# Moving the count, places and dispatch of a routed block into the next block's iteration, with four groups of small matmuls per block in place of five

### What is the reference?

```python
x = x + attn(layernorm(x))     # x: 4 x 2048 x 512, 16 heads of 32
h = layernorm(x)
gate = softmax(h @ Wg)         # 8 experts
top_val, top_idx = top_k(gate, 2)
top_w = top_val / (sum(top_val) + 1e-9)
x = x + sum_k top_w[k] * (h @ We[top_idx[k]])
```

### What was edited?

The count, the places and the dispatch of block r stood in iteration r+1; for the looped blocks they now stand at the head of iteration r+2 on TensorE, VectorE and GpSimd. The count's result goes to a bank of the projections instead of a bank of the scores. Scoring the experts, the gate's exponentials and the choice move towards the end of the iteration, the second normalisation moves behind the softmax sums and the transpose of V, and TensorE's small matmuls are regrouped: products with V come before the first logits, and the second logits follow the second products with V.

```diff
--- before.py
+++ after.py
@@ -283,7 +283,7 @@
     def gate_banks(r):
         if isinstance(r, int) and r >= NB - 2:
             return pr[:, 0, 0:P], pr[:, 1, 0:RK]
-        return flat[:, 0:P], flat[:, BANK:BANK + RK]
+        return flat[:, 0:P], pr[:, 1, 0:RK]
 
 
     id_in = sem("id_in")
@@ -599,17 +599,15 @@
             if projects:
                 evacuate(p, 4)
             exponentials(b, 1)
+            if projects:
+                evacuate(p, 5)
+            upper_a(b, 0)
             if routes:
                 keep_chunk(r, 2)
                 keep_chunk(r, 3)
             if projects:
-                evacuate(p, 5)
-            upper_a(b, 0)
-            if projects:
                 evacuate(p, 6)
             put(b, 1, 0)
-            if routes:
-                gate_exponentials(r)
             put(b, 1, 1)
             put(b, 1, 2)
             if projects:
@@ -619,6 +617,8 @@
             if projects:
                 evacuate(p, 8)
             upper_a(b, 1)
+            if routes:
+                gate_exponentials(r)
             if projects:
                 for o in range(9, OUTS):
                     evacuate(p, o)
@@ -715,12 +715,14 @@
                         xs, bass.IndirectOffsetOnAxis(slot[:, t, k:k + 1], 0), xn2[:, t, :], None).then_inc(listed, 16)
 
         def iteration(b, projects, routes, normalises):
+            if not known(b) or b >= 2 and b < NB:
+                dispatch(b - 2)
             if not (known(b) and b == NB):
                 weights(b, 0)
                 put(b, 0)
                 weights(b, 1)
                 put(b, 1)
-            if routes:
+            if known(b) and b >= NB - 1:
                 dispatch(b - 1)
 
         pool.memset(kdi[:, :, :, :], 0.0).then_inc(k_zero, 1)
@@ -979,6 +981,8 @@
 
         def iteration(b, projects, routes, normalises):
             r, p = b - 1, b + 1
+            if not known(b) or b >= 2:
+                find_places(b - 2)
             if known(b) and b == NB - 1:
                 final_iteration(b, r)
                 return
@@ -997,10 +1001,10 @@
                 split_chunk(p, 3)
             maxima(b, 0)
             shift(b, 0)
+            sums(b, 0)
+            transpose_v(b, 0)
             if routes:
                 apply2(r)
-            sums(b, 0)
-            transpose_v(b, 0)
             transpose_weights(b, 0)
             maxima(b, 1)
             shift(b, 1)
@@ -1011,17 +1015,16 @@
             lower_a(b, 0)
             transpose_weights(b, 1)
             add_bias(b, 1)
-            if routes:
-                score_experts(r)
-                choose(r)
             transpose_v(b, 1)
             add(b, 0, 0)
             add(b, 0, 1)
             statistics2(b, 0)
             statistics2(b, 1)
             if routes:
-                find_places(r)
+                score_experts(r)
             lower_a(b, 1)
+            if routes:
+                choose(r)
             if normalises:
                 apply1(b + 2)
 
@@ -1033,9 +1036,9 @@
             variances2(r)
             maxima(b, 0)
             shift(b, 0)
-            apply2(r)
             sums(b, 0)
             transpose_v(b, 0)
+            apply2(r)
             transpose_weights(b, 0)
             maxima(b, 1)
             shift(b, 1)
@@ -1143,6 +1146,8 @@
                         pe.wait_ge(w_lo_done, C + w)
                 if not (known(p) and p == 0 and o < 2):
                     pe.wait_ge(out_done, p * OUTS + o - 1)
+                if o == 1 and not (known(p) and p < 3):
+                    pe.wait_ge(pl, (p - 2) * P_STEPS)
                 n = 0
                 for c in range(C):
                     if o == 0:
@@ -1158,7 +1163,7 @@
                 pe.wait_ge(q_in, b * (16 * NA) + 16 * NA)
                 pe.wait_ge(k_in, b * (16 * NA) + 16 * NA)
                 if not (known(b) and b < 2):
-                    pe.wait_ge(pl, (b - 1) * P_STEPS)
+                    pe.wait_ge(gt, (b - 2) * G_STEPS + 3)
             if first == 0 and not (known(b) and b == 0 and u == 0):
                 pe.wait_ge(shift_done, b * NU + u)
             for t in range(first, last):
@@ -1218,10 +1223,9 @@
             if c == 0:
                 if known(r) and r >= NB - 2:
                     pe.wait_ge(out_done, NB * OUTS)
+                    pe.wait_ge(pl, r * P_STEPS)
                 else:
                     pe.wait_ge(shift_done, b * NU + NU)
-                if not (known(r) and r == 0):
-                    pe.wait_ge(pl, r * P_STEPS)
             pe.wait_ge(xT2_done, r * C + c + 1)
             for q in range(P // 32):
                 on = slice(32 * q, 32 * q + 32)
@@ -1230,6 +1234,8 @@
 
         def count_chosen(r):
             pe.wait_ge(gt, r * G_STEPS + G_STEPS)
+            if not (known(r) and r >= NB - 2):
+                pe.wait_ge(out_done, (r + 3) * OUTS)
             _, rk = gate_banks(r)
             pe.matmul(rk[:, 0:TPB * NE], mem.before[:, :], chosen[:, :, :], start=True, stop=False)
             for t in range(TPB - 1):
@@ -1243,6 +1249,8 @@
 
         def iteration(b, projects, routes, normalises):
             r, p = b - 1, b + 1
+            if not known(b) or b >= 2 and b < NB:
+                count_chosen(b - 2)
             if known(b) and b == NB - 1:
                 scores(b, 0, 0, OCT)
                 scores(b, 1, 0, OCT)
@@ -1275,33 +1283,31 @@
                 transpose2(r, 0)
                 transpose2(r, 1)
             if projects:
-                project(p, 4, 5)
+                project(p, 4, 6)
+            if attends:
+                times_v(b, 0)
             if routes:
                 logits(b, r, 0)
                 logits(b, r, 1)
                 transpose2(r, 2)
                 transpose2(r, 3)
             if projects:
-                project(p, 5, 6)
+                project(p, 6, 8)
             if attends:
-                times_v(b, 0)
+                project_out(b, 0)
+            if projects:
+                project(p, 8, 9)
+            if attends:
+                times_v(b, 1)
             if routes:
                 logits(b, r, 2)
                 logits(b, r, 3)
             if projects:
-                project(p, 6, 8)
-            if attends:
-                project_out(b, 0)
-            if projects:
-                project(p, 8, 9)
-            if routes:
-                count_chosen(r)
-            if attends:
-                times_v(b, 1)
-            if projects:
                 project(p, 9, OUTS)
             if attends:
                 project_out(b, 1)
+            if known(b) and b == NB:
+                count_chosen(r)
 
         pe.wait_ge(id_in, 16)
         for c in range(C):
```

More of the change, by code:

```diff
@@ L1284, in iteration @@
             if projects:
-                project(p, 5, 6)
-            if attends:
-                times_v(b, 0)
-            if routes:
-                logits(b, r, 2)
-                logits(b, r, 3)
-            if projects:
                 project(p, 6, 8)
@@ L1296, in iteration @@
                 project(p, 8, 9)
-            if routes:
-                count_chosen(r)
             if attends:
                 times_v(b, 1)
+            if routes:
+                logits(b, r, 2)
+                logits(b, r, 3)
             if projects:
```

### What does the profiler show before the change?

One profiled execution on the slowest core, in us unless ns is written; L12 is line 12 of the kernel. 1 busy time (PEld: TensorE's weight loads), 2 busy tenths in 40 slices (PEclk: granted clock), 3 DMA queues, 4 the chain that ended last, 5 costly groups with the idle time before them and its releaser, 6 DMA issues.

```text
span 1450.2 us, 31420 instructions
## 1 busy us (share of the span) xinstructions
PE 1377.0 (95%) x10480; PEld 1124.7 (78%) x10481; DVE 885.4 (61%) x2193; ACT 556.5 (38%) x967; POOL 472.5 (33%) x334
## 2 busy tenths in 40 slices
PE   6979999999999999999999999773999999999997
PEld 5868888888888888888888888552878888888886
DVE  5447676586676765765766666668455555555553
ACT  4435455364454553544645535442111111111110
POOL 2011222323322323233223222322265444544544
PEclk9999999999999999999999999976999999999999
DMA  6866756757667676576676765776699888888986
GB/s 228 261 200 182 224 158 217 215 167 245 200 189 219 179 217 200 174 239 197 183 227 189 209 201 148 237 255 213 124 177 185 167 164 163 167 163 157 173 159 82
DMA packets 208283, 277.46 MB, mean 191 GB/s; under 512 B 15920, under 2 KB 114608, under 8 KB 205616
## 3 DMA queue, kind: packets, MB, share of 16 engines
q1 hardware_dynamic: 178496, 206.51, 49.7%
q0 software_dynamic: 29680, 69.48, 22.4%
HBM read 133.01 MB, written 142.93 MB: 190 GB/s over the span
## 4 chain that ended last, share of the span: by engine, by line
PE 89%; issue 3%; SPq 2%; DMA 2%; DVE 2%; ACT 1%; POOL 1%; POOLq 0%; DVEq 0%; ACTq 0%
PE p_pr L1151 34%; PE p_ex_fo L1462 26%; PE p_gp L1200 12%; PE p_sc L1167 4%; PE p_ex_tp L1445 4%; PE p_pv L1185 4%; PE p_gp L1133 2%; PE p_gp L1213 2%; PE p_sc L1228 1%; DMA q_scratch<-s_outs 1%; POOL xs_scratch L714 1%; SPq L422 1%; SPq L496 0%; SPq L376 0%; DMA s_xin<-x 0%
## 5 line engine op out<-in xcount | busy, mean ns | idle before, releaser
L1151 PE MATMUL p_pr<-s_xT,s_w_split 128*128 128x512 f32 x2304 | 550.0, 395 | 8.1 <-ACT s_outs L529 7.8
L1151 PEld LDWEIGHTS p_pr<-s_xT,s_w_split 128*128 128x128 f32 x2304 | 429.0, 189 | 102.3 <-ACT s_outs L529 8.1
L1462 PE MATMUL p_ex_fo<-s_w_hi,s_ex_xT 128*128 x1080 | 371.4, 405 | 1.9 <-DVE s_ex_xT L1411 1.5
L1386 POOL DMA_INDIRECT out<-s_ex_y,s_row_of x135 | 210.2, 1557 | 241.8 <-DMA out<-s_ex_y,s_row_of 99.1
L1462 PEld LDWEIGHTS p_ex_fo<-s_w_hi,s_ex_xT 128*128 128x128 f32 x1080 | 203.7, 189 | 43.8 <-issue 2.4
L1399 ACT CAST s_ex_xT<-p_ex_tp 128x512 fp32r<-128x512 f32 x135 | 79.3, 587 | 366.8 <-PE p_ex_tp L1445 366.8
L689 POOL TENSOR_TENSOR s_wts<-s_wts,s_total 128x1024 f32<-128x1024 f32 x32 | 75.6, 2362 | 443.0 <-DVE s_total L783 443.0
L1462 PE MATMUL p_ex_fo<-s_w_lo,s_ex_xT 128*128 x540 | 211.8, 392 | 0.0
L1427 DVE TENSOR_SCALAR s_ex_y<-p_ex_fo,s_weight 128x512 f32<-128x512 f32 x135 | 101.4, 751 | 163.2 <-PE p_ex_fo L1462 144.1
L714 POOL DMA_INDIRECT xs_scratch<-s_xn,s_slot x128 | 128.1, 1001 | 203.0 <-DVE s_slot L915 161.5
L1200 PE MATMUL p_gp<-s_wo,s_a_split 128*128 128x512 f32 x768 | 184.7, 397 | 3.8 <-DVE s_x L814 3.1
(11 more groups left out here) (136 smaller groups left out, 1403.5 us busy)
## 6 DMA issues: line engine op xcount, KB each, us to landing
s_ex_x<-xs_scratch SPq DMA_DIRECT2D x135, 260.0 KB, 2.9
s_xin<-x SPq DMA_DIRECT2D x16, 1024.0 KB, 6.3
q_scratch<-s_outs SPq DMA_DIRECT2D x64, 256.0 KB, 4.9
s_q<-q_scratch SPq DMA_DIRECT2D x64, 256.0 KB, 4.5
k_scratch<-s_outs SPq DMA_DIRECT2D x64, 256.0 KB, 4.1
s_kdi<-k_scratch SPq DMA_DIRECT2D x64, 256.0 KB
v_scratch<-s_outs SPq DMA_DIRECT2D x64, 256.0 KB, 3.5
s_v<-v_scratch SPq DMA_DIRECT2D x64, 256.0 KB, 4.5
```

Source lines behind the costliest of these rows:

```text
L1151: mm = pe.matmul(pr[:, o % 2, :], w_split[:, sp_, w, c, f:f + P], xT[:, mp, c, :], start=(n == 0), stop=(n == 3 * C - 1))
L1386: pool.indirect_dma_start(out, bass.IndirectOffsetOnAxis(row_of[:, r:r + 1].bitcast(U32), 0), yout[:, r % U, :], None, compute_op=ALU.add) ...
L1462: mm = pe.matmul(fo[:, r % U, :], xT[:, r % U, s_, c, :], w.rearrange("p e m -> p (e m)"), start=(k == 0), stop=(k == 3 * C - 1))
```

### How long did it take before?

| | |
|---|---|
| time, median of 3 runs | 1450.83 us (1447.4 to 1453.06) |
| the profiled execution's own time, its span | 1451.99 us, 1450.2 us |
| busy TensorE, VectorE, ScalarE, GpSimd | 1377.0, 885.4, 556.5, 472.5 us |
| mean granted TensorE clock | 0.977 of full speed; 1.00 from 130 to 840 us |
| L714, dispatch of routed rows (GpSimd, 128 indirect stores) | 128.1 us in all, mean 1001 ns, 4.1 us to landing |
| L1151, projections (TensorE, 2304 matmuls) | 550.0 us, 34% of the chain that ended last |

### Faster or slower?

New time over old: 1.042, so slower.

The changed kernel takes 1511.24 us (median of 4 runs, 1509.75 to 1513.6) against 1451.06 us before (median of 4): 1.042 times as long, 95% interval 1.0403 to 1.0438. It is 60 us slower, where 1461 us were forecast and 1471 us was the upper end of the range.

The account below looks back on a forecast made before the run. TensorE was taken to set the time inside a block, so only its own sequence and new waits counted. 1451 - 5 + 13 + 4, less some overlap, gave 1461 us, range 1448 to 1471.

Parts of the forecast that it names:

- one boundary less: TensorE, between projections and small matmuls: about 0.2 us a block saved, perhaps 0.5, 3 to 7 us over 14 blocks.
- residual additions that queue behind the places: VectorE's queue, next iteration: additions wait for count and places, stalling TensorE 0.8 to 1.2 us a block, some 13 us.
- the last attention block: No projections fill TensorE; normalisation moves behind sums and transpose of V, so transposes and tail move by 4 us.
- the moved second normalisation would just meet the transposes that need it: In blocks other than the last attention block, the later normalisation on VectorE should be just in time; no cost added.

### Why was the prediction wrong?

The forecast was 1461 us (1448 to 1471), from three terms: 5 us gained by one boundary less, 13 us lost to residual additions that queue behind the places, 4 us lost in the last attention block. The direction was right, the size was not.

- **The step that failed** was the sentence that in the other blocks the moved second normalisation would just meet the transposes that need it. It counted when VectorE would reach the normalisation, and gave the buffer that it overwrites no term. Moving the dispatch to the head of the next iteration put its eight indirect stores, 1.27 us apart on GpSimd, right ahead of the next write to their source. In one block the last is issued at 431.65, the normalisation has its scale at 437.59, and the buffer is free at 440.57, 8.9 us after the issue. The 4.1 us to landing that the page before gave were measured where those stores shared the DMA engines with stores of V, and not with the load of the next input.
- **The main cause of the 60 us is this write that waits for a read of the block before.** VectorE's second normalisation waited 41.7 us in 13 blocks for the dispatch to land. In 12 of them the stretch from the second scores to the products with V grew from 8.57 to between 11.03 and 14.45 us, 47.1 us in all. TensorE's idle time there is 24.8 us; projections behind it took 5.70 to 7.78 us, where they took 5.75 in the blocks without a wait, which adds 6.9 us: in 7 of the 12 blocks the granted clock fell, down to 0.50. The remaining 15 us are transposes that run at the pace of the normalisation's tiles, in part at half clock. With a second buffer for these rows, and nothing of the order changed, the kernel took 1461.95 us in place of 1511.24.
- **Why the landing took so long** is the load of the next input, 1 MB, which the sync queue issues in the same block at 426.48, in the middle of the eight stores (422.7 to 431.7). That load itself took 9.7 us there, where its median had been 6.3 before. With that load issued behind two stores of Q, the normalisation found the buffer free 5.97 us after the last issue, and the kernel took 1461.35 us. The load alone is not the loss: with the move undone and the new order of the small matmuls kept, the load still falls among the stores and the landing takes 9.5 to 11.6 us, but the last store is issued 5.3 us earlier in the block, and the normalisations wait 2.4 us in the whole run. The Trainium skill, in "DMA: Bandwidth & Descriptors", section "Queues, rings and completion order", says that each DMA engine takes turns between the queues that have work for it, a packet at a time; the trace agrees as far as it goes: from 431.7 to 436.2 us packets of the dispatch's queue took 48.6% of the DMA engines' time and those of the sync queue 49.8%.
- **The additions that queue behind the places** cost 0.56 to 0.57 us a block, 7.4 us over 13 blocks, where 0.8 to 1.2 us a block, 13 us in the sum, were forecast. The mechanism was right: with the wait for the dispatch gone by the second buffer it is still there, and a block lasts 57.89 us against 57.34 us with the move undone.
- **One boundary less** was priced well at about 0.2 us a block: with the regrouping alone a block lasts 57.34 us in place of 57.55. Over 13 blocks this is about 3 us, where the sum took 5. With the regrouping kept and the move undone the kernel took 1452.49 us.
- **The last attention block** was sized at 4 us. From its start to the first expert tile's transposes passed 92.1 us in place of 81.3, 10.8 us more. With the move undone it is 86.0 us, 4.7 us more than before, and VectorE waits 1.3 us for the dispatch in it: so the new order by itself accounts for about what was forecast. With the move and a second buffer it is 89.5 us. So the move adds 3.5 us without the buffer's wait, and the wait for the buffer the last 2.6 us. Of the 3.5 us, 1.7 us is that the second half of the scores begins later, with the count and the places ahead of it; the rest stays open.
- **The sum from the traces**: 13 blocks of 3.97 us more (61.52 in place of 57.55, from the first counted block to the last) are 51.6 us, the last block 10.8 us, less 1.1 us in the expert stage and plus 0.3 us ahead of them: 61.6 us, the difference of the spans.
- **That 1461.95 us with the second buffer is close to the forecast of 1461 us is in part luck.** The two terms of a block and the last block's came out at 3, 7 and 8 us in place of 5, 13 and 4, and these misses nearly cancel.

The table loads that the split of exponentials added, 26 of 1.28 us on ScalarE, cost nothing that can be seen: they are in the kernel with the move undone too, at 57.34 us a block.

### What carries over to other kernels?

When a transfer out of a buffer is moved later, look for the next write to that buffer before anything else: the time from the last issue to the landing belongs in the sum, with the transfers that will share the DMA engines then, and not with the median that the page gives for its old place. In a stream that keeps TensorE full, a wait can cost more than its length, as the work behind it runs at the pace of the late producer and in part at a lower clock: here waits of 2.1 us in the mean cost 3.9 us a block. If a second buffer doesn't fit, moving a large load out of the way by a few microseconds can free as much, as it did here (1461.35 us against 1461.95).

### What did the runs show of the hardware that was not expected?

- The last of the same eight indirect stores of 260 KB landed 8.5 to 9.4 us after its issue in the 12 blocks of the changed kernel with a load of 1 MB in flight, 3.8 us in the block that loads none, and 3.9 to 5.2 us in the same 12 blocks with the load issued later. The Trainium skill, in "DMA: Bandwidth & Descriptors", section "Anatomy of one DMA — SWDGE (gpsimd) path", gives about 2.0 us plus bytes over 436 GB/s per DMA, by which an estimate for 260 KB is 2.6 us; here 4.1 us was the median before, and what decided was the measured 8.5 to 9.4 us.
- Waits of TensorE of nearly the same length left different clocks behind: after 2.37 us the projections took 7.78 us with the granted clock at 0.50, after 2.35 us in another block 5.70 us with the granted clock at 1.00. No rule follows from these runs.
